# A two-layer graph network on one core: VectorE's adds and placing matrices one step ahead, edge tables two prologue steps ahead

## The chip, the cores and the metric

The kernel runs on one core of a Trainium2 chip. The core has TensorE (matmuls, PE in the profile), VectorE (DVE), ScalarE (ACT), GpSimd (POOL) and SyncE (SP, which here only issues transfers), each with its own list of instructions, and 16 DMA engines. The metric is the device time of one execution, in microseconds. Three executions of the kernel before took 2267.99, 2271.24 and 2273.07 us; the median is 2271.24 us.

## The reference

Two graph layers over 6250 nodes with 512 values each and 106250 weighted edges, sorted by their destination. `w0`, `w1` and `b` stand for the two weight matrices and the second layer's bias.

```python
def conv(h, w):                       # aggregate over the edges, with weights
    support = h @ w
    return segment_sum(support[src] * edge_weight[:, None], dst, 6250)

h = maximum(layernorm(x), 0)
x = x + conv(h, w0)
h = maximum(layernorm(x), 0)
x = x + relu(conv(h, w1) + b)
```

The last 6250 edges drawn are loops (source and destination the same node), in among the others after the sort.

## The kernel before

The matrix product and the sum over edges are exchanged: the kernel first sums the gathered rows of h for each node and then multiplies by the weights. It has a prologue and two layers.

**Prologue.** 24 steps normalise x, two tiles of 128 nodes each, and store h to memory in f16 with its remainder. Beside them the edge lists are turned into tables: for each chunk of 128 edges an index table (`idxT`), the place of each destination in a window of 42 nodes (`relT`) and the weight in three bf16 parts (`w3`). Two numbers place this work: `TABLES` is the step at which POOL starts it (`table_dst`, `table_rank`, `table_step`; VectorE's 25 pieces of `works` go two to a step from `TABLES + 2`), and `SPLIT` the step at which the turned tables are copied on ScalarE and POOL; VectorE's two `count` calls stand at `SPLIT + 4` and `SPLIT + 5`. At the end VectorE makes a flag from the counts (the general path for other graphs is not taken here), and all engines start the first layer.

**A layer** is 50 blocks of 4 groups of 4 chunks. Blocks go in pairs: one body of the loop does `m = 0` (even) and `m = 1` (odd). In one block with number `bl`, `q` counting its groups:

- POOL gathers the 16 chunks of rows (L582, 128 rows of 2 KB each). It waits for the block's indices (`s_idx`), which VectorE copies into `idx_now` one block ahead (`stage_indices`, L1020, at q = 0), and for each group for the sum four groups back (`s_sum`), whose rows buffer it takes.
- TensorE: `add_up(bl, q)` (L871) multiplies the group's rows by the matrices of weights, 8 matmuls, into bank 0 or 1. ScalarE copies the sum out (L752). `fold_up` (L889) of the group before turns it into 42 columns for each of 4 slices, in bank 4, which is one buffer: it waits until VectorE has added the fold before it (`s_add`). At q = 1 the projection of a tile of 128 finished nodes follows (`project`, L846, 8 matmuls), behind `add_up(bl, 1)` and the fold of group 0. The last body of a layer has more projections in other places.
- VectorE, in each step q: `make_hot` (L1247) for the group three further on, which waits for the sum of the group before; `add_in` (L1324), which waits for a fold (`s_fold`) and adds it to `aggT`; and a step of `finish`. In the first layer `finish_first` has step 1 at q = 1 (waits for the projection, L1200, L1202, L1205), step 2 at q = 2 (L1208, L1210, after ScalarE's L722), step 3 at q = 3 (L1215, L1218, after ScalarE's L733 and L734). In the second layer `finish_second` has L1225 and L1231.
- In the first layer alone loops that were left out of the chunks are added: five placing matrices (`place_loops`, L1294) are multiplied by a tile's loop weights at the start of the fold at q = 2 (L885, which waits for `s_place`), VectorE makes the tile's weight and two diagonals from it (`loop_weights` L1306, `diagonal` L1300), TensorE multiplies at the block's end (`loops_first` L899, `loops_second` L908), and VectorE adds the first product (`add_loops`, L1314).

Each engine takes its instructions in the order of the code; so the order is set by hand, by where a call stands in `body`. `nc.values_load_multi...` reads the four window starts `base` of a block's groups into registers; `base[k]` is that of group k of the pair.

## Time and profile before

| | us |
|---|---|
| median of three runs | 2271.24 |
| lowest and highest | 2267.99, 2273.07 |
| the profiled execution | 2264.47 |
| span of its instructions | 2262.9 |
| busy: PE / DVE / ACT / POOL | 1812.7 / 1002.5 / 513.5 / 1594.4 |
| mean granted clock of TensorE | 0.881 |

Busy is the time in which an engine works on an instruction; what an engine spends in waiting or on issuing is not in it. A stretch is given in microseconds from the start of the span. The prologue lasts to about 108 us (first gather at 108.28), the first layer's gathers to 1211.6 us, the second layer's from 1244.74 to 2244.1 us. The granted clock is a share of 2.4 GHz; it has two levels, 1.0 and 0.5, so that 0.85 means 30% of the time at the lower one.

### The profile page before, as it was taken

The page shows a single profiled execution, that of the slowest core. Times are in us where ns is not written, and L with a number is a line of the kernel's source. Part 1 is how long each engine was busy: PE and PEld are TensorE (multiplying, and loading weights), DVE is VectorE, ACT ScalarE, POOL GpSimd, SP SyncE. Part 2 cuts the span into 40 slices and gives each one's busy share as a digit, 9 for nine tenths or more (in the row PEclk, how much of TensorE's full clock was granted, in tenths as well). Part 3 has the DMA queues.
Part 4 walks back from the last instruction along what each step waited for, and adds up shares of the span by engine and source line. Part 5 has one row for each costly group of instructions (what it writes and reads, how often), then busy time and mean ns, then how long its engine had stood idle before and what let it go on. Part 6 is the DMA issues. An engine that isn't in the chain of part 4 may idle for free.

```text
span 2262.9 us, 32351 instructions
## 1 busy us (share of the span) xinstructions
PE 1812.7 (80%) x8238; PEld 1042.6 (46%) x8238; DVE 1002.5 (44%) x3261; ACT 513.5 (23%) x849; POOL 1594.4 (70%) x1682
## 2 busy tenths in 40 slices
PE   0178888888888888888888778888888888788887
PEld 0035565656565555555554334444444444444443
DVE  8764545454545454545455223333333333333333
ACT  5624222222222222222223111111111111111111
POOL 7777767666766676667663777777777777777775
PEclk9987888888888888888889789988998989989999
DMA  8687877777777777777775777777777777777776
GB/s 273 230 250 236 248 242 225 242 227 233 231 238 231 227 235 239 231 226 237 237 232 165 217 219 238 235 232 237 237 238 237 233 234 237 237 237 237 234 234 189
DMA packets 188082, 525.94 MB, mean 232 GB/s; under 512 B 32107, under 2 KB 34501, under 8 KB 188053
## 3 DMA queue, kind: packets, MB, share of 16 engines
q0 software_dynamic: 128000, 419.53, 62.6%
q1 hardware_dynamic: 60053, 106.08, 13.2%
q8 instruction: 11, 0.18, 0.0%
q14 instruction: 18, 0.15, 0.0%
HBM read 474.26 MB, written 51.20 MB: 232 GB/s over the span
## 4 chain that ended last, share of the span: by engine, by line
PE 46%; POOL 17%; issue 14%; DVE 11%; DMA 9%; DVEq 1%; ACT 1%; SPq 1%; POOLq 0%
PE ps L871 18%; POOL rows L582 17%; PE ps L889 11%; PE ps L846 9%; DMA rows<-h_dram,idx_now 9%; DVE scratch L1247 3%; PE ps L899 3%; PE ps L908 2%; DVE place L1294 1%; DVE stats L1202 1%; DVE ps L1200 1%; PE ps L885 1%; DVE aggT L1324 1%; DVE stats L999 1%; DVEq L1247 1%
## 5 line engine op out<-in xcount | busy, mean ns | idle before, releaser
L582 POOL DMA_INDIRECT rows<-h_dram,idx_now x1600 | 1515.8, 947 | 623.8 <-issue 483.7
L871 PE MATMUL ps<-rows,scratch 128*128 128x512 f16 x3200 | 948.4, 438 | 172.9 <-DMA rows<-h_dram,idx_now 169.0
L871 PEld LDWEIGHTS ps<-rows,scratch 128*128 128x128 bf16 x3200 | 324.8, 114 | 689.3 <-DMA rows<-h_dram,idx_now 332.1
L1247 DVE SCALAR_TENSOR_TENSOR scratch<-ps,relT,w 128x126 bf16<-128x126 f32 x1612 | 447.9, 339 | 388.9 <-PE ps L871 345.6
L752 ACT ACTIVATE scratch<-ps 128x512 f32<-128x512 f32 x400 | 237.9, 595 | 1369.1 <-PE ps L871 1369.1
L889 PEld LDWEIGHTS ps<-fold,scratch 128*128 128x128 f32 x3200 | 480.5, 220 | 109.7 <-issue 59.9
L889 PE MATMUL ps<-fold,scratch 128*128 128x42 f32 x3200 | 465.7, 302 | 33.8 <-DVE aggT L1324 33.8
L846 PE MATMUL ps<-wmat,scratch 128*128 128x512 f32 x752 | 350.2, 609 | 0.0
L1324 DVE TENSOR_TENSOR aggT<-aggT,ps 128x168 f32 x400 | 128.9, 322 | 248.0 <-PE ps L889 247.4
L846 PEld LDWEIGHTS ps<-wmat,scratch 128*128 128x128 f32 x752 | 137.3, 193 | 137.6 <-issue 137.6
L1225 DVE TENSOR_TENSOR ps<-ps,scratch 128x512 f32<-128x512 f32 x49 | 34.2, 699 | 310.5 <-PE ps L846 310.5
L885 PE MATMUL ps<-tile_loops,place 128*128 (+1 forms) x245 | 31.9, 177 | 131.7 <-DVE aggT L1324 131.6
L1200 DVE TENSOR_TENSOR ps<-scratch,ps 128x512 f32<-128x512 f32 x49 | 34.1, 696 | 196.7 <-PE ps L846 196.7
L885 PEld LDWEIGHTS ps<-tile_loops,place 128*128 128x128 bf16 x245 | 23.0, 99 | 160.7 <-issue 154.8
L908 PE MATMUL ps<-diag_b,scratch 128*128 128x128 f32 (+1 forms) x392 | 68.0, 331 | 7.3 <-DVE diag_b L1300 5.6
L899 PE MATMUL ps<-diag_a,xl 128*128 128x128 f32 (+1 forms) x392 | 73.1, 344 | 0.0
L722 ACT ACTIVATE std<-mv,eps 128x1 f32<-128x1 f32 x49 | 14.4, 294 | 256.1 <-DVE mv L1205 256.1
L826 PE MATMUL ps<-ident,rows 128*128 128x128 f32 x21 | 5.2, 426 | 80.5 <-DVE rows L1125 68.4
L908 PEld LDWEIGHTS ps<-diag_b,scratch 128*128 128x128 f32 (+1 forms) x392 | 64.2, 248 | 8.7 <-DVE diag_b L1300 8.7
L1294 DVE TENSOR_SCALAR place<-ps,tile_node 128x128 bf16<-128x128 f32 x245 | 67.7, 343 | 0.0
L899 PEld LDWEIGHTS ps<-diag_a,xl 128*128 128x128 f32 (+1 forms) x392 | 64.0, 247 | 0.5 <-issue 0.5
L695 ACT ACTIVATE scratch<-aggT 128x512 f32 (+1 forms) x94 | 58.8, 625 | 0.9 <-DVE aggT L1324 0.8
(114 smaller groups left out, 705.0 us busy)
## 6 DMA issues: line engine op xcount, KB each, us to landing
rows<-h_dram,idx_now POOLq DMA_INDIRECT x1600, 3.8
scratch<-in_x_dram SPq DMA_DIRECT2D x24, 512.0 KB, 4.3
h_dram<-scratch SPq DMA_DIRECT2D x24, 512.0 KB, 3.0
scratch<-in_x_dram SPq DMA_DIRECT2D x48, 256.0 KB, 4.9
xl<-in_x_dram SPq DMA_DIRECT2D x48, 256.0 KB
h_dram<-scratch SPq DMA_DIRECT2D x48, 256.0 KB, 3.6
y_dram<-scratch SPq DMA_DIRECT2D x48, 256.0 KB, 4.3
scratch<-y_dram SPq DMA_DIRECT2D x48, 256.0 KB, 6.3
```

The source lines that it names most:

```text
L582: pool.indirect_dma_start(out=rows[:, k, :], out_offset=None, in_=h_dram[l][:, :], in_offset=bass.IndirectOffsetOnAxis(ap=idx_now[:, m, k: ...
L695: act.activation(stage[:, b], aggT[:, :, bass.ds(t * P, P)], ACT.Copy).then_inc(s_stage, 1)
L752: act.activation(agg[:, q % 2, :], ps[:, q % 2, :], ACT.Copy).then_inc(s_evac, 1)
L846: last = nc.tensor.matmul(ps[:, 6 + b, :], sums(k), wmat[:, l, k, :], start=(k == 0), stop=(k == KD - 1))
L871: last = nc.tensor.matmul(ps[:, q % 2, :], hot3[:, q, c, :], rows[:, q * GC + c, part_ * D:(part_ + 1) * D], start=(c == 0 and part_ == 0) ...
L885: nc.tensor.matmul(slot_sum, place[:, j, :], tile_loops[:, bass.ds(u, 1), j, :].rearrange("p t a -> p (t a)"), start=(j == 0), stop=(j == ...
L889: last = nc.tensor.matmul(ps[:, 4, k * WIN:(k + 1) * WIN], agg[:, q % 2, k * P:(k + 1) * P], fold[:, :], start=True, stop=True)
L899: last = nc.tensor.matmul(loop_sum[:, k * P:(k + 1) * P], xl[0:n, k * P:(k + 1) * P], diag_a[0:n, :], start=True, stop=True)
L908: last = nc.tensor.matmul(loop_next[:, k * P:(k + 1) * P], ht[0:n, b, k * P:(k + 1) * P], diag_b[0:n, :], start=True, stop=True)
L1247: last = nc.vector.scalar_tensor_tensor(out=hot3[:, q, k, 0:3 * WIN].rearrange("p (a j) -> p a j", a=3), in0=places, scalar=relT[:, bass.d ...
L1294: last = nc.vector.tensor_scalar(place[:, j, :], offsets[:, DROP - 1 - j:DROP - 1 - j + P], tile_node[:, bass.ds(u, 1)], None, ALU.is_equal)
L1324: nc.vector.tensor_tensor(cols, cols, ps[:, 4, 0:KD * WIN].rearrange("p (k j) -> p k j", k=KD), ALU.add).then_inc(s_add, 1)
```

## The change

Four edits, all in where calls stand.

1. `k = m * GB + q - 1` in place of `- 2`: in step q VectorE adds the fold of the group before, not of the one before that. The loop's tail then has one add left over instead of two. With it `loop_weights` moves from q = 3 to q = 2, still ahead of the add of the same fold.
2. `add_loops` waits for one more add, which is already behind it in the order.
3. `place_loops` moves from the end of step q = 1 to step q = 0, behind the copy of indices.
4. `TABLES` from 4 to 2 and `SPLIT` from 18 to 16.

```diff
--- before.py
+++ after.py
@@ -61,7 +61,7 @@
     ROUNDS = STEPS // XB
     WHOLE = E // P
     GEN = WHOLE + 1
-    TABLES, SPLIT = 4, 18
+    TABLES, SPLIT = 2, 16
     assert ROUNDS * XB == STEPS and ROUNDS == 6 and STEPS * LN == TILES - 1
     assert TILES % 2 and LATE == 3 and BLOCKS % 2 == 0 and LAG == 4 and BLOCKS == TILES + 1
     assert N < 8192 and NAT * R <= 1024 and BLOCK * LAG * NODES_PER_ROW + FAR + 2 * WIN < FIRST
@@ -1342,29 +1342,28 @@
                                 skip_runtime_bounds_check_because="dst names nodes of the graph")[1]
                             for q in range(GB):
                                 make_hot(l, bl * GB + q + AHEAD, (q + AHEAD) % GB)
-                                k = m * GB + q - 2
-                                if l == 0 and q == 3 and not (begin and m == 0):
+                                k = m * GB + q - 1
+                                if l == 0 and q == 2 and not (begin and m == 0):
                                     loop_weights(bl - 1, bl * GB + 1)
                                 if k >= 0:
                                     add_in(2 * i + k // GB, k % GB, base[k])
                                 if l == 0 and q == 0 and not begin:
-                                    add_loops(bl - 2, GB * bl - (1 if m else 0))
+                                    add_loops(bl - 2, GB * bl)
                                 if l == 0 and begin and m and q == 0:
                                     loop_tables()
                                 if q == 0:
 
                                     stage_indices(l, bl + 1, 1 - m)
+                                if l == 0 and q == 0 and not (begin and m == 0):
+                                    place_loops(bl - 1)
                                 if last and m:
 
                                     ending(*((TILES - 4, q + 1) if q < 3 else (TILES - 3, 1)))
                                 elif take and q:
                                     finish(l, n, m, m, 16 * (i - LAG // 2 + 1),
                                            None if first else 16 * (i - LAG // 2), (q,))
-                                if l == 0 and q == 1 and not (begin and m == 0):
-                                    place_loops(bl - 1)
                                 if l == 0 and take and q == 2:
                                     diagonal(diag_b, t, s_lb, s_db)
-                        add_in(2 * i + 1, GB - 2, base[2 * GB - 2])
                         if last:
                             ending(TILES - 3, 2)
                         add_in(2 * i + 1, GB - 1, base[2 * GB - 1])
```

Every engine keeps the same instructions; TensorE's list is the same to the row. On VectorE, in an even block of the first layer that has a tile (`m = 0`; aggT is the table of sums, place the five placing matrices, scratch the matrices of weights, tile_projected the semaphore of the projection, group_folded that of the fold), from the copy of indices on, stood before:

```order
L1020 COPY idx_now<-idxT 128x16 [waits first_loops_added]
L1247 SCALAR_TENSOR_TENSOR scratch<-ps,relT,w 128x126 [waits group_summed]
L1247 SCALAR_TENSOR_TENSOR scratch<-ps,relT,w 128x126 x3
L1200 TENSOR_TENSOR ps<-scratch,ps 128x512 [waits tile_loaded00,tile_projected]
L1202 BN_STATS stats<-ps 128x6 [waits residual_added]
L1205 BN_AGGR mv<-stats 128x2 [waits tile_halves]
L1294 TENSOR_SCALAR place<-ps,tile_node 128x128 x5
L1247 SCALAR_TENSOR_TENSOR scratch<-ps,relT,w 128x126 [waits group_summed]
L1247 SCALAR_TENSOR_TENSOR scratch<-ps,relT,w 128x126 x3
L1324 ISA [waits group_added,group_folded]
L1324 TENSOR_TENSOR aggT<-aggT,ps 128x4x42
L1208 RECIPROCAL rstd<-std 128x1 [waits tile_std]
```

and stands now at the same place:

```order
L1020 COPY idx_now<-idxT 128x16 [waits first_loops_added]
L1294 TENSOR_SCALAR place<-ps,tile_node 128x128 x5
L1247 SCALAR_TENSOR_TENSOR scratch<-ps,relT,w 128x126 [waits group_summed]
L1247 SCALAR_TENSOR_TENSOR scratch<-ps,relT,w 128x126 x3
L1324 ISA [waits group_added,group_folded]
L1324 TENSOR_TENSOR aggT<-aggT,ps 128x4x42
L1200 TENSOR_TENSOR ps<-scratch,ps 128x512 [waits tile_loaded00,tile_projected]
L1202 BN_STATS stats<-ps 128x6 [waits residual_added]
L1205 BN_AGGR mv<-stats 128x2 [waits tile_halves]
L1247 SCALAR_TENSOR_TENSOR scratch<-ps,relT,w 128x126 [waits group_summed]
L1247 SCALAR_TENSOR_TENSOR scratch<-ps,relT,w 128x126 x3
L1306 TENSOR_REDUCE loop_w<-ps 128x1 [waits group_folded]
```

The add has moved from two steps behind the row that waits for the projection (L1200) to ahead of it, and the placing matrices to ahead of both; the reduction of the loop weights, which waits for the next fold, has come up from the step behind.

On VectorE one step further in the same block, from the step of the tile's shift at q = 2 on, before (rstd, std and shift are the tile's normalisation, diag_a and diag_b the two diagonals):

```order
L1208 RECIPROCAL rstd<-std 128x1 [waits tile_std]
L1210 SCALAR_TENSOR_TENSOR shift<-mv,rstd 128x1 [waits tile_rstd]
L1300 TENSOR_SCALAR diag_b<-ident,loop_w 128x128 [waits second_loops_product]
L1247 SCALAR_TENSOR_TENSOR scratch<-ps,relT,w 128x126 [waits group_summed]
L1247 SCALAR_TENSOR_TENSOR scratch<-ps,relT,w 128x126 x3
L1306 TENSOR_REDUCE loop_w<-ps 128x1 [waits group_folded]
L1300 TENSOR_SCALAR diag_a<-ident,loop_w 128x128 [waits first_loops_product,tile_loop_weights]
```

and now:

```order
L1306 TENSOR_REDUCE loop_w<-ps 128x1 [waits group_folded]
L1300 TENSOR_SCALAR diag_a<-ident,loop_w 128x128 [waits first_loops_product,tile_loop_weights]
L1324 ISA [waits group_added,group_folded]
L1324 TENSOR_TENSOR aggT<-aggT,ps 128x4x42
L1208 RECIPROCAL rstd<-std 128x1 [waits tile_std]
L1210 SCALAR_TENSOR_TENSOR shift<-mv,rstd 128x1 [waits tile_rstd]
L1300 TENSOR_SCALAR diag_b<-ident,loop_w 128x128 [waits second_loops_product]
```

The tile's shift stood ahead of the wait for the fold of q = 1 and stands behind it now.

On VectorE at q = 0 of the odd block (`m = 1`), from the load of the window starts on, before:

```order
L1339 TENSOR_LOAD base_i
L1247 SCALAR_TENSOR_TENSOR scratch<-ps,relT,w 128x126 [waits group_summed]
L1247 SCALAR_TENSOR_TENSOR scratch<-ps,relT,w 128x126 x3
L1324 ISA [waits group_added,group_folded]
L1324 TENSOR_TENSOR aggT<-aggT,ps 128x4x42
L1314 TENSOR_TENSOR aggT<-aggT,ps 128x4x128 [waits group_added,first_loops_product]
L1020 COPY idx_now<-idxT 128x16 [waits first_loops_added]
L1247 SCALAR_TENSOR_TENSOR scratch<-ps,relT,w 128x126 [waits group_summed]
```

and now:

```order
L1339 TENSOR_LOAD base_i
L1247 SCALAR_TENSOR_TENSOR scratch<-ps,relT,w 128x126 [waits group_summed]
L1247 SCALAR_TENSOR_TENSOR scratch<-ps,relT,w 128x126 x3
L1324 ISA [waits group_added,group_folded]
L1324 TENSOR_TENSOR aggT<-aggT,ps 128x4x42
L1314 TENSOR_TENSOR aggT<-aggT,ps 128x4x128 [waits group_added,first_loops_product]
L1020 COPY idx_now<-idxT 128x16 [waits first_loops_added]
L1294 TENSOR_SCALAR place<-ps,tile_node 128x128 x5
```

The rows up to the copy read the same, but the add is now that of the block before's last group, whose fold TensorE does behind the first sum of this block; it was that of the group before.

## Rows read from the trace of the kernel before

**Rows 1.** Busy time by stretch, engines from PE to POOL, clock, DMA, GB/s

```profile
130.80:1191.90 1061.10, 918.21 (x4364) 581.70 (x4364) 530.21 (x1757) 281.02 (x462) 726.92 (x768) 0.85 0.76 234
...
1244.70:2262.90 1018.20, 833.65 (x3608) 426.90 (x3608) 336.76 (x1149) 145.66 (x250) 756.01 (x800) 0.90 0.77 231
...
240.00:300.00 60.00, 51.17 (x264) 31.53 (x262) 31.10 (x102) 15.82 (x29) 44.52 (x48) 0.92 0.83 259
```

**Rows 2.** Timeline of POOL: start us, length us, instruction, idle before

```profile
1210.67 0.95 POOL L582 DMA_INDIRECT rows<-h_dram,idx_now  x1 [0.30 <-issue]
1244.74 0.94 POOL L582 DMA_INDIRECT rows<-h_dram,idx_now  x1 [33.13 <-issue]
...
2243.11 0.94 POOL L582 DMA_INDIRECT rows<-h_dram,idx_now  x1 [0.30 <-issue]
```

**Rows 3.** First layer: POOL's group (busy, idle), then waits (us, times, longest)

```profile
L582 POOL DMA_INDIRECT rows<-h_dram,idx_now x768 | 726.9, 947 | 333.0 <-issue 214.5 <-DVE idx_now L1020 69.8 <-PE ps L871 48.8
...
POOL rows L582 <- DVE idx_now L1020: 69.8, 27, 4.9
PE ps L885 <- DVE aggT L1324: 128.9, 44, 3.0
POOL rows L582 <- PE ps L871: 48.8, 44, 2.7
```

**Rows 4.** Timeline of TensorE's matmuls in one even block, number 26

```profile
700.00 3.68 PE L846 MATMUL ps<-wmat,scratch 128*128 128x512 f32 x8
...
703.52 1.89 PE L871 MATMUL ps<-rows,scratch 128*128 128x512 f16 x8
...
708.44 0.67 PE L885 MATMUL ps<-tile_loops,place 128*128 x5 [3.03 <-DVE aggT L1324]
...
709.87 3.53 PE L871 MATMUL ps<-rows,scratch 128*128 128x512 f16 x8
```

**Rows 5.** Timeline of VectorE and ScalarE in the same block

```profile
703.82 0.70 DVE L1200 TENSOR_TENSOR ps<-scratch,ps 128x512 f32<-128x512 f32 x1 [3.18 <-PE ps L846]
...
707.86 0.32 DVE L1324 TENSOR_TENSOR aggT<-aggT,ps 128x168 f32 x1
...
708.28 0.16 DVE L1210 SCALAR_TENSOR_TENSOR shift<-mv,rstd 128x1 f32<-128x1 f32 x1
...
708.62 0.78 ACT L733 ACTIVATE scratch<-ps,shift,rstd 128x512 f32<-128x512 f32 x1 [1.53 <-DVE shift L1210]
```

**Rows 6.** Chain of waits there: start us, us, what

```profile
714.27 0.96 PE ps L899 x8
...
716.13 1.73 PE ps L871 x8
717.86 0.82 PE ps L889 x8
```

**Rows 7.** Timeline of index copy and of POOL's first gather of two blocks

```profile
716.33 0.17 DVE L1020 COPY idx_now<-idxT 128x16 int32 x1 [0.16 <-DVE aggT L1314]
...
720.24 0.95 POOL L582 DMA_INDIRECT rows<-h_dram,idx_now  x1 [0.30 <-issue]
...
742.21 0.94 POOL L582 DMA_INDIRECT rows<-h_dram,idx_now  x1 [2.27 <-DVE idx_now L1020]
```

**Rows 8.** Timeline of TensorE at the end of each layer

```profile
1229.40 1.10 PE L846 MATMUL ps<-wmat,aggT 128*128 128x512 f32 x2 [1.51 <-DVE aggT L1314]
...
2247.70 0.98 PE L889 MATMUL ps<-fold,scratch 128*128 128x42 f32 x8
```

**Rows 9.** Prologue: VectorE's group L1011, then the timeline of its end

```profile
L1011 DVE SCALAR_TENSOR_TENSOR shift<-mv,rstd 128x2 f32<-128x2 f32 (+1 forms) x25 | 9.0, 361 | 0.9
...
103.39 1.15 POOL L488 TENSOR_TENSOR scratch<-wmat,scratch 128x512 f16<-128x512 f32 x1
...
105.35 0.14 DVE L1050 CAST flag_i<-flag_f 1x1 int32<-1x1 f32 x1
...
108.28 1.13 POOL L582 DMA_INDIRECT rows<-h_dram,idx_now  x1 [3.74 <-issue]
```

## The prediction, made before the changed kernel was run

> **What bounds the kernel now.** I read the stretches first. GpSimd (POOL) gathers 100 blocks of 16 chunks, 50 for each layer, and each layer is one stretch. In layer 1 its gathers start 1.2495 us apart: (2243.11 - 1244.74) / 799 = 1.2495 [rows 2], so a block takes 16 x 1.2495 = 19.99 us, and the reader is to see that this stretch has no slack on POOL: a gather of 0.95 us and a fixed 0.30 us, over and over. That is the floor of this design. In layer 0 the stretch from the first gather of its second block to the first of its last, 130.8 to 1191.9, holds 768 gathers, 48 blocks [rows 3], in 1061.1 us: 22.11 us each [rows 1]. The floor would be 48 x 19.99 = 959.6 us. So 101.5 us of layer 0 are lost by POOL waiting, and nothing else in the kernel can give as much.
>
> The table of waits of that stretch says for what POOL waits [rows 3]: 69.8 us for the staged indices, 48.8 us for TensorE's sums, which free the rows buffer (each entry has the fixed 0.30 us in it). So TensorE is late there, and POOL, which runs at most four groups ahead, is held. The same table has TensorE's own wait: 128.9 us at L885, 44 times 2.93 us, on VectorE's add of L1324. Busy time says the rest [rows 1]: TensorE is busy 918.21 of 1061.10 us; 918.2 and 128.9 leave 14 us, waits on the first blocks' rows. TensorE bounds layer 0, at 19.13 us of work a block plus 2.7 us of waiting averaged over all 48 (2.93 in the 44 that have a tile).
>
> Where the 2.93 us come from is seen in one block [rows 4, 5]. The projection (L846) starts at 700.00 and ends at 703.68; TensorE sums one more group (703.52, 1.89 us) and then stands for 3.03 us, until 708.44. Its fold needs bank 4 emptied, by the add of the group before, which was folded ahead of the projection. VectorE could have added it then, but in its order the step behind the projection stands first: it waits for the projection, starts L1200 at 703.82, then the statistics, five placing matrices, four matrices of weights, and only at 707.86 comes the add, done at 708.18. And the group that follows the idle time takes 3.53 us for the same eight matmuls that took 1.89: the granted clock is at the lower of its two levels, as it is for 30% of this stretch (mean 0.85), against 20% of layer 1 (0.90) [rows 1].
>
> **The change, part by part.**
> *The add one step ahead.* The same adds, the same count. In step q=1 VectorE now waits for the fold of q=0, which TensorE does ahead of the projection, adds (0.32 us), and only then waits for the projection. By 703.5 in the block shown the add is long done, and the fold behind the next sum finds its bank free: 44 x 2.93 = 128.9 us leave TensorE's row of work. Then 918.2 us of busy time in 48 blocks are left, 19.13 us a block, under POOL's 19.99. The bound passes to POOL, and the gain is not 128.9 but what POOL loses now: 1061.1 - 959.6 = **101.5 us**. That holds even if none of the low clock comes back.
> What the added waits hold: at q=2 the fold of q=1 is waited for before rstd and shift (L1208, L1210), which ScalarE's two activations need (0.78 us each), which the second loop product needs. Today shift stands before that fold. After the fold VectorE has a reduction, diag_a and the add, then shift: about 1.3 us (0.16, 0.29, 0.32, 0.15, 0.16 and gaps; 708.28 against 707.86 shows the pace), then 1.55 us on ScalarE: 2.9 to 3.0 us. TensorE meanwhile has a sum of 1.73, a fold of 0.82 and the first loop product of 0.96, 3.51 us at the high clock [rows 6]. Hidden, by 0.5 us; more where it waits for rows. Cost 0; bounds 0 and 44 x 0.5 = 22 us.
> *Indices.* In odd blocks q=0 has an add ahead of the staging of indices, and waits for a fold that TensorE does behind a whole sum. The copy stood at 716.33; it would come after the fold of 717.86 to 718.68, the add and L1314: about 720.0, 3.7 us later, where POOL's next block began at 720.24 [rows 7]. In a stretch bound by TensorE that cover of 0.2 us is thin. Bound by POOL it is wide: TensorE then trails the gathers by some 4.6 us (last gather of layer 1 at 2243.11, fold of its sum at 2247.70 [rows 8]), so the first group of a block, whose last gather starts 3.75 us after its first, is summed 8 to 9 us after the block's gathers began, the index is staged 4 us later, and POOL asks for it at 20. In even blocks the order to the staging is as before; they lose 2.0 us now (742.21, a wait of 2.27 with the fixed 0.30 in it), and that goes because TensorE is no longer late. Cost 0; bounds 0 and 24 x 2.0 = 47 us.
> *Placing matrices at q=0.* A part of the 4 us that lie between L1200 and L1324 [rows 5], moved ahead of two sets of weights that are used three groups on. They leave the path behind the projection; the projection of 3.68 us and a sum stand between them and the fold that reads them. Cost 0; if they delayed the index copy they would belong to rival (b), but they stand behind it.
> *Layer 1.* It has the add one step ahead too, but POOL is the bound there. Gain 0 of 998 us, bounds 0 and 0: its 799 steps leave nothing to win, and its adds have the cover of the floor.
> *The passage to layer 1.* The last gather of layer 0 starts at 1210.67, the last two projections at 1229.40: 18.73 us, since TensorE is late. When it trails POOL as in layer 1, that is 4.59 us to the fold [rows 8], 0.82 for it, 0.96 for each of two loop products, and from there 2.49 as now (a fold of 0.98 and an idle 1.51): 9.8 us, 9 less. A few matmuls at the low clock may cost 1 us of it. I take **-8 us**, bounds -9 and -4. What follows to the first gather of layer 1 (15.3 us) stays.
> *The prologue.* Table work starts two steps earlier and every piece keeps its place beside the others; two plain normalisation steps stand at the end instead of before it. The end is set by the last POOL row (L488 at 103.39, 1.15 us) and the store behind it; the flag is made at 105.35, with 3 us until the first gather, at 108.28 [rows 9], so flag and counts have cover. What can change is how often VectorE and POOL hold each other up: L1011 takes 361 ns in the mean over 25 where its like, L1210, takes 160 [rows 5, 9]: 5.0 us in all. Value **-0.5 us**, bounds -5 and +5.
> The Trainium skill ("SBUF — State Buffer", section "SBUF: two separate sides") says that VectorE and GpSimd take one pair of ports in turn, and the one that comes second stands still for the whole instruction. L1011 at 361 ns agrees. By that rule moving the table work removes no collision, it only moves them, and the prologue term would be 0 instead of -0.5.
>
> **Sum.** -101.5 - 8 - 0.5 = -110 us. Against the profiled execution (2264.47 us, span 2262.9) that is 2154.5 us. The median of the runs is 2271.24, 6.8 us above that execution; -110 from the median gives 2161 us. I predict **2161 us** for the median.
>
> **Rivals.**
> (a) *TensorE stays the bound of layer 0.* For: 19.13 us of work against 19.99 is a margin of 0.86 us only, and its clock might sink with more waits for rows. Against: at the high clock a block is 4 x (1.73 + 0.82) + 3.68 + 0.67 + 2 x 0.96 = 16.5 us [rows 4, 6]; the idle 3 us precede the slow group in each block, and in the windows of 240 to 300 us POOL issued 48 gathers in 60 us, its floor, with a clock of 0.92 and 259 GB/s [rows 1]. If it lost 1.5 us more a block: (19.13 + 1.5) x 48 = 990, gain 71 and 5 in the passage: 2195 us.
> The Trainium skill ("TensorE: Matmul & The Clock Gate", section "HAM oscillation — how this bites in real kernels") says that an array left idle falls to half its clock and the next matmuls run cold. The trace agrees: 3.53 us after the 3.03 us of idling, 1.89 before. By that rule the work left is nearer to 18.5 us (16.5, and 2 for a fifth of the block at half rate, layer 1's share) than to 19.13, which speaks against (a).
> (b) *The indices are still late in every second block.* If VectorE's way from the fold to the copy keeps 2.0 us of POOL's wait in 24 blocks: 47 us less gain, 2208 us. Against it is the cover of 8 us worked out above.
> (c) *Slower: the wait moves to the second loop product.* The chain fold, add, shift, two activations, second loop product is now in TensorE's row. It has 3.5 us of cover and needs 3.0. If nothing of it were hidden (ScalarE busy with the copy of a sum and with L710 in front of the pair, VectorE's weights in between), TensorE would wait 3.5 us in place of 2.93: (3.5 - 2.93) x 44 = +25 us, 2296 us. It decides from 2.93 us uncovered a block. Against: ScalarE has that sum's copy and L710 done before, since they wait only for the sum ahead of the fold.
> (d) *No change:* another add or matrix takes the place of the one moved, for the same 2.9 us: 2271 us. I find none in the order: each fold's add now stands within 0.5 us behind its fold.
>
> **How the numbers follow.** Forecast 0.80, (a) 0.09, (b) 0.05, (c) 0.03, (d) 0.03. The forecast's own range is 2150 to 2178: the passage and prologue bounds, a part of the 22 us, and the few us between medians. (a) is taken in up to 2195. Range 2148 to 2195. About 0.2% (4.5 us) is what can be told from no change: faster 0.94, same 0.03, slower 0.03.
>
> **What would show it.** Right: L885's wait on L1324 is gone; gathers of layer 0 start 1.25 us apart nearly everywhere, 48 blocks in about 960 us; TensorE waits for rows (DMA) in layer 0 as in layer 1, with a clock near 0.9; moved bytes near 259 GB/s there; the last projections of layer 0 start about 10 us after its last gather; layer 1 keeps 998 us; first gather near 108 us. Wrong: POOL waits on idx_now or on L871 for more than 10 us in layer 0; L908 waits for ScalarE or for diag_b; the gathers slow down beyond 1.25 us with the denser traffic; or the first gather comes later than 113 us.

## The result, and the profile of the changed kernel

Four executions of the changed kernel took 2173.89 to 2176.87 us, median **2175.55 us**; four of the kernel before, on the same chip, 2267.99 to 2273.07, median 2271.09. The ratio is 0.958, with a 95% interval of 0.9564 to 0.9597: 95.5 us less. The forecast was 2161 us, 110 less: some 14.6 us too low, with the time inside its range. The profiled execution took 2173.89 us.

The page of the changed kernel, its span and busy times, the groups of POOL's gathers and of TensorE's sums (busy, mean ns of one, idle before and its releaser):

```profile
span 2172.3 us, 32351 instructions
...
PE 1759.3 (81%) x8238; PEld 985.8 (45%) x8238; DVE 1012.1 (47%) x3261; ACT 508.1 (23%) x849; POOL 1596.3 (73%) x1682
...
L582 POOL DMA_INDIRECT rows<-h_dram,idx_now x1600 | 1517.7, 949 | 528.7 <-issue 498.8
L871 PE MATMUL ps<-rows,scratch 128*128 128x512 f16 x3200 | 927.6, 422 | 281.0 <-DMA rows<-h_dram,idx_now 276.3
```

The waits of POOL in 130 to 1110 us, then those of TensorE in the 48 blocks (us, times, longest):

```profile
POOL rows L582 <- issue: 220.9, 725, 0.3
POOL rows L582 <- PE ps L871: 9.1, 30, 0.3
POOL rows L582 <- DVE idx_now L1020: 8.2, 27, 0.3
...
PE ps L871 <- DMA rows<-h_dram,idx_now: 117.0, 105, 3.8
PE ps L885 <- DVE aggT L1324: 1.3, 1, 1.3
```

Against [rows 3] the bound has changed hands. POOL's longest wait is now the fixed 0.3 us between two gathers; the entries for the index copy and for the sums are that same 0.3 us under another name. TensorE's 44 waits of 2.93 us at L885 are down to one of 1.3, and it waits for rows instead.

Busy time by stretch: the 48 blocks, the passage, layer 1 (PE, PEld, DVE, ACT, POOL, then clock, DMA share, GB/s):

```profile
131.20:1094.30 963.10, 843.58 (x4385) 507.22 (x4384) 530.75 (x1768) 276.86 (x463) 729.13 (x768) 0.91 0.83 258
1094.30:1152.20 57.90, 46.03 (x197) 27.14 (x196) 28.06 (x82) 15.95 (x28) 15.19 (x17) 0.82 0.43 137
1152.20:2172.30 1020.10, 850.71 (x3604) 442.79 (x3602) 348.66 (x1149) 145.48 (x249) 756.16 (x800) 0.87 0.77 231
```

The 768 gathers took 1061.1 us [rows 1] and take 963.1. TensorE's busy time there fell from 918 to 844 us for the same matmuls: its mean clock rose from 0.85 to 0.91. The middle row holds the passage, which did not go as forecast; its clock is 0.82.

From the starts of the gathers the two profiled executions divide so:

| stage, us | before | after | difference | forecast |
|---|---|---|---|---|
| to the first gather | 108.28 | 109.14 | +0.86 | -0.5 |
| layer 0, block 0 | 22.56 | 22.05 | -0.51 | 0 |
| layer 0, blocks 1 to 48 | 1061.08 | 963.12 | -97.96 | -101.5 |
| its last block, to its last gather | 18.75 | 18.76 | 0 | 0 |
| passage: last gather to layer 1's first | 34.07 | 39.08 | **+5.01** | **-8** |
| layer 1, first to last gather | 998.37 | 998.63 | +0.26 | 0 |
| last gather to the end | 19.79 | 21.52 | +1.73 | 0 |

The sum is -90.6 us, that of the spans. It is some 5 us less than the medians give, since the profiled execution of the kernel before lay 6.6 us under its median and that of the changed kernel 1.7. Of the 19.4 us by which the forecast gain is above this sum, 13.0 lie in the passage.

An odd block of the changed kernel, number 29 (counted from 0), on TensorE and VectorE:

```profile
701.40 0.98 PE L889 MATMUL ps<-fold,scratch 128*128 128x42 f32 x8
...
702.53 0.33 DVE L1324 TENSOR_TENSOR aggT<-aggT,ps 128x168 f32 x1 [1.82 <-PE ps L889]
...
703.93 0.17 DVE L1020 COPY idx_now<-idxT 128x16 int32 x1 [0.16 <-DVE aggT L1314]
...
704.04 1.38 DVE L1294 TENSOR_SCALAR place<-ps,tile_node 128x128 bf16<-128x128 f32 x5
704.55 0.84 PE L871 MATMUL ps<-rows,scratch 128*128 128x512 f16 x2 [1.73 <-DMA rows<-h_dram,idx_now]
...
709.41 6.46 PE L846 MATMUL ps<-wmat,scratch 128*128 128x512 f32 x8
709.76 0.33 DVE L1324 TENSOR_TENSOR aggT<-aggT,ps 128x168 f32 x1 [3.31 <-PE ps L889]
...
715.91 0.70 DVE L1200 TENSOR_TENSOR ps<-scratch,ps 128x512 f32<-128x512 f32 x1 [5.82 <-PE ps L846]
...
717.44 0.27 PE L885 MATMUL ps<-tile_loops,place 128*128 x5
```

The add at 709.76 is done while the projection runs, and the fold's first rows (L885, 717.44) start without a wait. TensorE, which now waits for rows, does this projection at the lower clock, 6.46 us in place of 3.68 [rows 4], and it costs nothing: POOL goes on at its pace, since it is held back by nothing here. The index copy at 703.93 comes 11.2 us after the block's gathers began (692.75) and is asked for at 712.75: 8.8 us of cover.

### The profile page after: what moved, and what is told of

It reads as the page before. It is cut to its first block, busy times and chain, and to the rows that moved or that the text cites. A ratio compares the mean times of both kernels' runs of the same rounds, so it can differ in the third digit from the quotient of the medians.

```text
span 2172.3 us, 32351 instructions
## 1 busy us (share of the span) xinstructions
PE 1759.3 (81%) x8238; PEld 985.8 (45%) x8238; DVE 1012.1 (47%) x3261; ACT 508.1 (23%) x849; POOL 1596.3 (73%) x1682
## 4 chain that ended last, share of the span: by engine, by line
PE 29%; POOL 28%; issue 21%; DMA 15%; DVE 5%; ACT 1%; DVEq 1%; SPq 0%; POOLq 0%; ACTq 0%
POOL rows L582 28%; DMA rows<-h_dram,idx_now 15%; PE ps L871 12%; PE ps L846 9%; PE ps L889 6%; DVE stats L999 1%; PE ps L899 1%; PE ps L908 1%; DVE scratch L1247 0%; DVE aggT L1314 0%; ACT wmat L646 0%; DVE aggT L1324 0%; DVE rows L1125 0%; DVE scratch L1017 0%; DMA h_dram<-scratch 0%
## 5 line engine op out<-in xcount | busy, mean ns | idle before, releaser
L871 PE MATMUL ps<-rows,scratch 128*128 128x512 f16 x3200 | 927.6, 422 | 281.0 <-DMA rows<-h_dram,idx_now 276.3
L871 PEld LDWEIGHTS ps<-rows,scratch 128*128 128x128 bf16 x3200 | 298.6, 108 | 801.1 <-DMA rows<-h_dram,idx_now 478.6
L889 PEld LDWEIGHTS ps<-fold,scratch 128*128 128x128 f32 x3200 | 463.4, 212 | 76.0 <-issue 19.0
L889 PE MATMUL ps<-fold,scratch 128*128 128x42 f32 x3200 | 441.9, 292 | 15.4 <-DVE aggT L1324 15.4
L1324 DVE TENSOR_TENSOR aggT<-aggT,ps 128x168 f32 x400 | 131.2, 328 | 645.1 <-PE ps L889 645.0
L846 PE MATMUL ps<-wmat,scratch 128*128 128x512 f32 x752 | 397.3, 677 | 3.3 <-ACT scratch L695 3.3
L846 PEld LDWEIGHTS ps<-wmat,scratch 128*128 128x128 f32 x752 | 156.5, 219 | 169.8 <-issue 166.3
L1200 DVE TENSOR_TENSOR ps<-scratch,ps 128x512 f32<-128x512 f32 x49 | 34.1, 696 | 175.7 <-PE ps L846 175.7
L1225 DVE TENSOR_TENSOR ps<-ps,scratch 128x512 f32<-128x512 f32 x49 | 34.3, 699 | 154.5 <-PE ps L846 154.5
L722 ACT ACTIVATE std<-mv,eps 128x1 f32<-128x1 f32 x49 | 14.4, 295 | 317.8 <-DVE mv L1205 317.8
L908 PE MATMUL ps<-diag_b,scratch 128*128 128x128 f32 (+1 forms) x392 | 54.8, 285 | 7.3 <-DVE diag_b L1300 5.6
L695 ACT ACTIVATE scratch<-aggT 128x512 f32 (+1 forms) x94 | 59.2, 629 | 0.7 <-DVE aggT L1324 0.7
L899 PE MATMUL ps<-diag_a,xl 128*128 128x128 f32 (+1 forms) x392 | 55.7, 285 | 0.0
L908 PEld LDWEIGHTS ps<-diag_b,scratch 128*128 128x128 f32 (+1 forms) x392 | 50.1, 200 | 8.7 <-DVE diag_b L1300 8.7
L899 PEld LDWEIGHTS ps<-diag_a,xl 128*128 128x128 f32 (+1 forms) x392 | 47.8, 192 | 0.5 <-issue 0.5
L733 ACT ACTIVATE scratch<-ps,shift,rstd 128x512 f32<-128x512 f32 x49 | 38.1, 777 | 37.6 <-DVE shift L1210 37.6
L492 POOL TENSOR_TENSOR scratch<-wmat,scratch 128x512 f16<-128x512 f32 x24 | 32.1, 1336 | 19.7 <-DVE scratch L1017 19.7
```

Source lines behind the costliest of these rows:

```text
L695: act.activation(stage[:, b], aggT[:, :, bass.ds(t * P, P)], ACT.Copy).then_inc(s_stage, 1)
L733: act.activation(ht[:, b, :], ps[:, bank, :], ACT.Relu, bias=shift[:, b, 0:1], scale=rstd[:, b, 0:1])
L846: last = nc.tensor.matmul(ps[:, 6 + b, :], sums(k), wmat[:, l, k, :], start=(k == 0), stop=(k == KD - 1))
L871: last = nc.tensor.matmul(ps[:, q % 2, :], hot3[:, q, c, :], rows[:, q * GC + c, part_ * D:(part_ + 1) * D], start=(c == 0 and part_ == 0) ...
L889: last = nc.tensor.matmul(ps[:, 4, k * WIN:(k + 1) * WIN], agg[:, q % 2, k * P:(k + 1) * P], fold[:, :], start=True, stop=True)
L899: last = nc.tensor.matmul(loop_sum[:, k * P:(k + 1) * P], xl[0:n, k * P:(k + 1) * P], diag_a[0:n, :], start=True, stop=True)
```

## The passage, read in the trace

The timeline of the last block of layer 0 in the changed kernel, VectorE, ScalarE and TensorE, from its first add on:

```profile
1110.33 0.33 DVE L1324 TENSOR_TENSOR aggT<-aggT,ps 128x168 f32 x1 [6.00 <-PE ps L889]
...
1111.58 1.38 DVE L1294 TENSOR_SCALAR place<-ps,tile_node 128x128 bf16<-128x128 f32 x5
...
1112.87 0.68 DVE L1200 TENSOR_TENSOR ps<-scratch,ps 128x512 f32<-128x512 f32 x1
...
1114.44 0.18 DVE L1205 BATCH_NORM_AGGREGATE mv<-stats 128x2 f32<-128x6 f32 x1 [0.15 <-DVE stats L1202]
...
1114.66 0.29 ACT L722 ACTIVATE std<-mv,eps 128x1 f32<-128x1 f32 x1 [4.16 <-DVE mv L1205]
1114.86 0.61 ACT L695 ACTIVATE scratch<-aggT 128x512 f32<-128x512 f32 x1
...
1115.52 6.51 PE L846 MATMUL ps<-wmat,scratch 128*128 128x512 f32 x8 [2.78 <-ACT scratch L695]
...
1132.15 10.15 PE L846 MATMUL ps<-wmat,aggT 128*128 128x512 f32 x16 [2.13 <-DVE aggT L1314]
```

In the kernel before, the same two steps (the copy that stages the tile, and its projection):

```profile
1214.46 0.63 ACT L695 ACTIVATE scratch<-aggT 128x512 f32<-128x512 f32 x1
...
1216.22 3.68 PE L846 MATMUL ps<-wmat,scratch 128*128 128x512 f32 x8
```

In the last body of a layer there are projections of three tiles instead of two, and at step q=0 of its odd block VectorE also does the step behind a projection. ScalarE's order there is: std (L722), which waits for that step, and only behind it the copy (L695) that stages the next tile for TensorE. In the changed kernel two things stand ahead of VectorE's step that did not before: the add, which now waits for a fold behind the group's sum (6.00 us of idle time in front of it; before, VectorE stood idle for 3.86 us there, for the loop product), and the five placing matrices (1.38). The staging waits for the chain, TensorE for the staging (2.78), and it then runs at the lower clock: 6.51 us where 3.68 stood, and 10.15 for the final 16 matmuls. Before the change TensorE was behind anyway and the copy was early enough: 1216.22 has no wait. The chain of waits shows one thing more behind them, the store of h that layer 1's gathers wait for. Of the changed kernel, then of the kernel before:

```profile
1132.15 10.16 PE ps L846 x16
...
1147.42 3.58 DMA h_dram<-scratch
1151.38 0.77 issue
1152.15 0.95 POOL rows L582
```

```profile
1241.63 1.97 DMA h_dram<-scratch
```

In the profiled executions of all eleven kernels below, too, this store takes 1.97 to 2.00 us, also where its surroundings are those of the changed kernel. So 1.6 of the +5.0 us of the passage look like the chance of one execution.

The rest is a reading of one trace; the runs below try it.

## Experiments

Each was timed against the kernel before on the same chip: e1 to e4 on one chip (kernel before 2273.62 us), e5 to e8 on a second (2270.34), e9 to e11 on a third (2272.17). The changed kernel itself was timed on another occasion (kernel before 2271.09), so differences of a few us to it are to be read by the ratios. Stages are those of one profiled execution.

**e1_place_back: the change without the moved placing matrices.**

```diff
-                                if l == 0 and q == 0 and not (begin and m == 0):
-                                    place_loops(bl - 1)
 ...
+                                if l == 0 and q == 1 and not (begin and m == 0):
+                                    place_loops(bl - 1)
```

> The changed kernel with the placing matrices back behind the tile's step at q = 1 (edits 1, 2 and 4 stay). The fold behind the projection then waits for the placing matrices: from L1200 0.7 + 0.7 + 0.2 us and gaps, then 1.4 us of L1294, so about 1.5 us a block where the kernel before waited 2.93. Theory A (the wait is VectorE's queue behind the projection, and TensorE's busy time a block stays near the 19.1 us of the kernel before): 19.1 + 1.5 = 20.6 us a block, 48 blocks in 989 us, time about 2201 us. Theory B (a shorter idle gives back most of the low clock, busy time falls to the 17.6 us of the changed kernel): 19.1 us a block is under the 20.0 us of the gathers, 48 blocks in 960 to 965 us, time about 2176 us.

**e2_adds_only: the adds alone** (as e1_place_back, and `TABLES, SPLIT = 4, 18`).

> Edits 1 and 2 alone: adds one step ahead; placing matrices and table work as before. As the run before but for the prologue: theory A 2200 us, theory B 2175 us. First gather at 108.3 us as in the kernel before, against 109.1 us with the tables early. If the adds alone were all of the effect, the first layer's 48 blocks take 963 us; if the placing matrices are as large a part, they take up to 989 us.

**e3_place_only: the placing matrices alone**, in the kernel before.

```diff
+                                if l == 0 and q == 0 and not (begin and m == 0):
+                                    place_loops(bl - 1)
 ...
-                                if l == 0 and q == 1 and not (begin and m == 0):
-                                    place_loops(bl - 1)
```

> Edit 3 alone: placing matrices at q = 0, adds as before. The wait at L885 falls by the 1.4 us of L1294, from 2.93 to about 1.5 us. Theory A: 20.6 us a block, 48 blocks in 989 us, time about 2199 us. Theory B (clock comes back): the gathers bound it, about 963 us and 2173 us. If the adds are all of the effect: no change, 2271 us.

| | median, us | ratio to before, interval | blocks 1 to 48 | passage |
|---|---|---|---|---|
| changed kernel | 2175.55 | 0.958 (0.9564 to 0.9597) | 963.1 | 39.1 |
| e1_place_back | 2176.61 | 0.9572 (0.9545 to 0.96) | 968.1 | 33.7 |
| e2_adds_only | 2174.1 | 0.9556 (0.9529 to 0.9583) | 968.3 | 34.3 |
| e3_place_only | 2169.5 | 0.9541 (0.9515 to 0.9567) | 965.0 | 28.0 |

TensorE's waits in 131 to 1094 us, of e1_place_back, then of e3_place_only:

```profile
PE ps L885 <- DVE place L1294: 78.7, 45, 3.1
PE ps L871 <- DMA rows<-h_dram,idx_now: 21.5, 28, 2.4
```

```profile
PE ps L885 <- ACT scratch L752: 79.6, 43, 1.9
PE ps L871 <- DMA rows<-h_dram,idx_now: 17.7, 25, 1.6
```

and one block of e3_place_only, ScalarE, VectorE and TensorE:

```profile
715.96 0.58 ACT L752 ACTIVATE scratch<-ps 128x512 f32<-128x512 f32 x1
...
716.93 0.32 DVE L1324 TENSOR_TENSOR aggT<-aggT,ps 128x168 f32 x1
...
717.46 0.70 PE L885 MATMUL ps<-tile_loops,place 128*128 x5 [1.80 <-ACT scratch L752]
```

What the table of waits calls ScalarE's copy was done at 716.54, the add at 717.25, and TensorE starts 0.2 us later: it is the add that is waited for, now with 1.38 us less in front of it. So each part alone leaves a wait of 1.75 to 1.85 us where 2.93 stood (78.7 / 45; 79.6 / 43): the saving of one is not added to that of the other, because both stood in one chain. Yet each alone brings nearly all of layer 0's gain, 965 to 968 us against 963. By counting waits alone this is more than can be: 44 waits shortened by 1.1 us are some 50 us. The rest is TensorE's busy time: 862.47 us in e1_place_back and 860.00 in e3_place_only over the 963.1 us from 131.2, where it was 918 in 1061, at a clock of 0.90 for 0.85. TensorE came under POOL's floor with the wait only shortened. The expectation that the clock comes back held; the one that counted only the waits, near 2200 us, fell.

And the placing matrices alone came out lowest of the four (2169.5), with a passage of 28 us and not 34 or 39: it is the adds that are dear at the end of the layer. By the whole time this is a lead and no more, for the interval of e3_place_only overlaps those of the other three.

**e4_tables_only: the tables alone.**

```diff
-    TABLES, SPLIT = 4, 18
+    TABLES, SPLIT = 2, 16
```

> Edit 4 alone: table work two steps earlier. The trace of the changed kernel has the first gather 0.9 us later than the kernel before (109.14 against 108.28), so about +0.9 us, 2272 us. If the prologue's early start were worth what I took for it: -0.5 us. Both layers unchanged: 48 blocks of the first layer in 1061 us.

Measured 2273.2 us, ratio 0.9989 (0.9976 to 1.0003): no change. Its profiled execution was the longest of ten (2278.05 us), with 48 blocks in 1065.2 us and a passage of 36.87, in an order that is that of the kernel before: such are the differences between single executions. Its first gather is at 109.08, as in the changed kernel, where before has 108.28. The four kernels with old tables and a changed order (e2, e3, e9 and e10) have it at 107.4 to 107.7, all those with the new tables at 108.9 to 109.1. So this edit brings the first gather 0.6 to 1.7 us later; why the kernel before, with the old tables too, lies 0.6 to 0.9 us above those four is not shown. The step is seen in the last POOL row of the prologue (L488), which starts at 104.26 in the changed kernel where it stood at 103.39 [rows 9].

**e5_stage_first: in the last block ScalarE stages the tile ahead of its std.** Nothing else differs from the changed kernel; the lines from there on have numbers higher by 2.

```diff
                                 act.activation(agg[:, q % 2, :], ps[:, q % 2, :], ACT.Copy).then_inc(s_evac, 1)
+                                if last and (m, q) == (1, 0):
+                                    stage_tile(n + 1, 1 - m, t + 1, START + l * GROUPS + GB * bl)
 ...
-                                if last and (m, q) in ((0, 2), (1, 0)):
+                                if last and (m, q) == (0, 2):
```

> The changed kernel; in the last block of a layer ScalarE stages the next tile (L695) right behind the copy of the first sum, ahead of the tile's std (L722), which waits for VectorE's L1205. In the changed kernel TensorE waits 2.78 us for L695 there and then projects at the low clock (6.51 us for what takes 3.68), and the last 16 matmuls take 10.15 us where they took 7.10. Theory A (that wait is what makes the passage long, the low clock follows from it): the wait is 0, the projection takes 3.7 us, the passage falls from 39.1 by 2.8 to 8.7 us: time 2167 to 2173 us. Theory B (TensorE is late in the last block for its three projections anyway and would wait elsewhere): passage 38 to 39 us, time 2175 us.

2163.83 us, ratio 0.9529 (0.9505 to 0.9552): 11.7 us under the changed kernel (0.958, from 0.9564), by one call moved, and 8 us under the two kernels of the same chip that leave the call where it was (e7 and e8 below, 2171.9 and 2172.1). The passage takes 27.53 us, a gain beyond the 8.7 us that theory A allowed. ScalarE's std and TensorE's two projections in it:

```profile
1110.44 3.68 PE L848 MATMUL ps<-wmat,scratch 128*128 128x512 f32 x8
...
1112.53 0.29 ACT L722 ACTIVATE std<-mv,eps 128x1 f32<-128x1 f32 x1 [2.85 <-DVE mv L1207]
...
1124.24 8.64 PE L848 MATMUL ps<-wmat,aggT 128*128 128x512 f32 x16 [2.13 <-DVE aggT L1316]
```

The projection has no wait and runs at the high clock. It starts 3.15 us ahead of the last gather (1113.59), where it started 2.45 behind it (1115.52 against 1113.07); the last gather to the last projections is 10.65 us, and was 19.08. The passages differ by 11.55 us: 2.95 in front of the projection (2.78 of them the wait), 2.83 by its clock, 1.51 by the clock of the final 16, 1.60 by the store of h, and 2.65 by which TensorE lay further behind the gathers even before that place. The last part can't come from the moved call, the store's is probably the chance named above, and that the 1.51 us follow from the call is not shown. So the trace explains 5.8 us of the passage, of 8 to 11.7 in the medians; the rest stays open, though every execution is faster (2161.65 to 2165.51, against 2173.89 to 2176.87).

Over all kernels with full rows and the changed order the wait for the staged tile parts the passages. The fourth column goes from VectorE's first add in the last odd block (1110.33 in the changed kernel) to the final 16, the fifth from the last gather to the final 16:

| wait in front of the last odd block's projection, us | that projection, us | final 16, us | add to final 16, us | last gather to final 16, us | passage, us |
|---|---|---|---|---|---|
| none: e5, e9, e10 | 3.68 in each | 8.64, 7.11, 8.80 | 16.04, 16.04, 15.42 | 10.7, 13.6, 10.1 | 27.5, 28.9, 27.1 |
| none: e3, adds as before | 3.68 | 7.10 | another order | 12.6 | 28.0 |
| 1.5: e1, e2, e6 | 3.70, 3.70, 5.40 | 10.15, 8.70, 7.11 | 17.75, 17.73, 19.42 | 15.3, 17.4, 16.9 | 33.7, 34.3, 32.2 |
| 2.8: changed kernel | 6.51 | 10.15 | 21.82 | 19.1 | 39.1 |
| 1.9, 2.6: e8, e7, with more matmuls | 5.21, 6.71 | 8.80, 7.10 | 21.68, 22.25 | 19.4, 20.1 | 36.4, 35.4 |

The fourth column is the cleanest evidence. It is 16.04 us without the wait, and in every kernel without more matmuls what lies above that is the wait and the low clock of the projection behind it, to within 0.2 us: 5.78 us in the changed kernel, of 2.78 and 2.83; 3.38 in e6, of 1.49 and 1.72; 1.7 in e1 and e2, of 1.5 and 0.02. So the staged tile costs the changed kernel 5.6 us. The last column holds three things more that the order doesn't set: where TensorE stands against the gathers (that add starts 0.3 to 5.4 us ahead of the last gather), the clock of the final 16, and the late store. Such scatter is in the kernel before and e4 too, whose order there is the same: 34.07 and 36.87 us. So the wait for the staged tile is the main reason that the runs show for a passage that did not get shorter, and it is not the whole of it.

The final 16 matmuls vary for themselves. The idle time just ahead of them is 2.13 or 2.14 us in e1, e2, e5, e6, e9 and the changed kernel, and they take 7.11 to 10.15 us; of e1 and of e9:

```profile
1133.20 10.15 PE L846 MATMUL ps<-wmat,aggT 128*128 128x512 f32 x16 [2.14 <-DVE aggT L1314]
```

```profile
1129.56 7.11 PE L848 MATMUL ps<-wmat,aggT 128*128 128x512 f32 x16 [2.13 <-DVE aggT L1316]
```

**e6_place_late: in the last block the placing matrices stand behind the tile's step.**

```diff
-                                if l == 0 and q == 0 and not (begin and m == 0):
+                                if l == 0 and q == 0 and not (begin and m == 0) and not (last and m):
                                     place_loops(bl - 1)
 ...
+                                if l == 0 and q == 0 and last and m:
+                                    place_loops(bl - 1)
```

> The changed kernel; in the last block of the first layer the placing matrices stand behind the tile's step (L1200, L1202, L1205) as in the kernel before; everywhere else they stay at q = 0. TensorE's wait for L695 falls from 2.78 by the 1.3 us of the five L1294 to about 1.5 us, as in the runs with the placing matrices at their old place. Theory A: passage 39.1 less 1.3, and what the clock gives, up to 33.7 us as in those runs: time 2170 to 2174 us. Theory B: no change, 2175 us.

2165.61 us, ratio 0.9536 (0.9509 to 0.9562); passage 32.2 us. The wait for the staged tile is 1.49 us and was 2.78: less by 1.29, where 1.38 us were moved. What is left is as in e1_place_back and e2_adds_only (1.51 and 1.49), which share the moved add with it; e3_place_only, without it, has no wait there. The passage is 6.9 us shorter, more than was expected, but only a part of that is the moved work: 1.29 us of waiting and 1.11 by the projection (5.40 us for 6.51). The other parts, 3.04 by the final matmuls (7.11 for 10.15) and 1.60 by the store of h, vary in kernels with the same order there, and nothing shows that they follow from this edit. The time is below the 2170 to 2174 us of theory A, and its interval ends just under that of the changed kernel.

**e7_fill1 and e8_fill4: more work for TensorE**, one or four matmuls (`range(1)` or `range(4)`) ahead of each group's sum in layer 0, which the sum's own first matmul then overwrites.

```diff
                             pe.wait_ge(s_rows[q * GC + c], 16 * (l * BLOCKS + bl + 1))
+                            if l == 0 and c == 0:
+                                for _ in range(1):
+                                    nc.tensor.matmul(ps[:, q % 2, :], hot3[:, q, c, :], rows[:, q * GC, 0:D],
+                                                     start=True, stop=True)
```

> The changed kernel with one matmul of 128x512 f16 more for each group of the first layer, written into the sum's bank ahead of the sum, which overwrites it: 4 x 0.22 = 0.9 us of TensorE a block. Theory A (the gathers bound the first layer at 20.0 us a block, TensorE has 17.6 us of work): 18.5 us, nothing changes in the 48 blocks, 963 us; at most 1 us in the last block; time 2176 us. Theory B (TensorE is still the bound, just under the gathers' pace): 48 x 0.9 = 43 us more, 2218 us.

> The changed kernel with four such matmuls for each group of the first layer: 16 x 0.22 = 3.5 us a block. Theory A (TensorE's busy time is 17.6 us a block and its clock stays at 0.91): 21.0 us a block against 20.0 us, 48 blocks in 1010 us, time about 2225 us. Theory B (a busier TensorE is granted the high clock nearly always: 16.5 + 3.5 = 20.0 us): 48 blocks in 960 to 975 us, time 2178 to 2190 us.

2171.86 us (0.9559, 0.9536 to 0.9583) and 2172.1 us (0.9561, 0.9538 to 0.9584): neither is slower than the changed kernel (0.958), nor can either be told from it; 48 blocks take 968.0 and 965.3 us. The 48 blocks of e8_fill4, by its busy time:

```profile
131.20:1094.30 963.10, 920.82 (x5136) 548.81 (x5135) 537.64 (x1767) 284.14 (x462) 729.71 (x767) 0.99 0.82 257
```

About 750 matmuls more, and TensorE is busy 77 us longer, 19.2 us a block. At a high clock a group's sum takes 1.89 us for 8, so 16 matmuls are 3.5 to 3.8 us a block, up to 180 us in all; more than half of it is paid by the clock, which is granted at 0.99 now and was at 0.91 (0.92 with one matmul). Theory B's clock and 48 blocks held; its time, from 2178 us, was too high. With 920.82 us of work TensorE has as much as before the change (918.21 [rows 1]) and keeps up with POOL. What made the kernel before slow was not its work but its work and a stall in series.

**e9_adds_place_stage and e10_end_add: what is left over.** e9 is e5_stage_first with the tables as before. e10 has also the last adds of the body ahead of the last tile's step:

```diff
+                        add_in(2 * i + 1, GB - 1, base[2 * GB - 1])
+                        if l == 0 and last:
+                            add_loops(TILES - 1, GROUPS)
                         if last:
                             ending(TILES - 3, 2)
-                        add_in(2 * i + 1, GB - 1, base[2 * GB - 1])
-                        if l == 0 and last:
-                            add_loops(TILES - 1, GROUPS)
```

> Edits 1 to 3 with the tables as before (TABLES, SPLIT = 4, 18), and in the last block ScalarE stages the tile ahead of its std, as in e5_stage_first (2163.83 us, first gather 108.93). If the tables of edit 4 really delay the first gather (108.93 with them, 107.6 in the two kernels without), the first gather comes near 107.6 and the time is 2162.5, at or under 2163. If the first gather was chance, it stays near 108.9 and the time 2163.8. Passage in both: 27.5.

> As e9_adds_place_stage, and at the end of the last body VectorE adds the last fold, and in layer 0 the last loop product, ahead of the last tile's step instead of behind it. Theory: the last 16 projection matmuls of each layer wait for these adds, and what stands in front of them on VectorE is only 0.3 us long, so the passage falls by 0.3 to 1.5 us (27.5 to 26.0 to 27.2), time about 2162. Rival: the tile's step then comes late for what follows it, and the passage stays or grows, 2163 to 2165.

2164.48 us (0.9523, 0.9507 to 0.9539) and 2163.03 us (0.9518, 0.9503 to 0.9533). The first gather is at 107.43 and 107.69, as expected without edit 4, but in the time the microsecond isn't seen against e5_stage_first (0.9529): three kernels within 1.5 us, which their intervals don't part. The wait in front of the final 16 matmuls fell from 2.13 to 1.51 us and the passage from 28.93 to 27.13; only 0.6 us of that is the wait, and in the median e10 is not told from e9. All three beat both kernels that this study began with; against the changed kernel they save 11 to 12.5 us.

**e11_half_rows: half the bytes.** Each gather of the changed kernel moves 128 rows of 1 KB, and TensorE multiplies that half twice; the remainders are left out, and other rows are read.

```diff
-                                        out=rows[:, k, :], out_offset=None, in_=h_dram[l][:, :],
+                                        out=rows[:, k, 0:D], out_offset=None, in_=h_dram[l].rearrange("n (a d) -> (n a) d", a=2),
 ...
-                                    rows[:, q * GC + c, part_ * D:(part_ + 1) * D],
+                                    rows[:, q * GC + c, 0:D],
```

> The changed kernel with every gather moving 128 rows of 1 KB in place of 2 KB, and TensorE multiplying the half that came twice: the remainders are left out and other rows are read. Theory A: the 1.25 us from one gather to the next, which bounds both layers, is POOL's own time for an instruction of 128 rows, whatever they hold: layer 0 stays at 963 us for 48 blocks, layer 1 near 998, the time at 2170 to 2176, and only the landing is quicker. Rival B: the transfers hold POOL back (moved 258 GB/s, DMA share 0.83): the pace falls with the bytes, to TensorE's 16.5 to 18 us a block in layer 0, some 100 us less in layer 0 and more in layer 1, 2000 us or below.

2167.04 us, ratio 0.9543 (0.9523 to 0.9564), somewhat below the 2170 to 2176 of theory A and far from rival B's 2000. Its 48 blocks by busy time, and POOL in it:

```profile
131.20:1094.30 963.10, 830.09 (x4384) 487.87 (x4384) 532.88 (x1768) 276.50 (x463) 730.10 (x766) 0.93 0.50 153
```

```profile
699.64 0.95 POOL L582 DMA_INDIRECT rows<-h_dram,idx_now  x1 [0.30 <-issue]
700.89 0.95 POOL L582 DMA_INDIRECT rows<-h_dram,idx_now  x1 [0.30 <-issue]
```

At 153 GB/s in place of 258 the pace is the same 1.25 us: 48 blocks take 966.2 us, layer 1 998.66. The floor is POOL's own time for a gather of 128 rows, not the transfers; what is quicker is the landing (2.8 us in the median in place of 3.8). The 8.5 us under the changed kernel lie in the passage, 28.66 us. It has the wait for the staged tile too (2.72 us) and yet a short passage: before that wait TensorE is 5.9 us ahead of the last gather (fold at 1110.23, gather at 1116.13), where it was 1.3 ahead with full rows. The earlier landing seems to give back what the wait takes.

## Why the prediction came out as it did

**The main term** was forecast at -101.5 and was -98.0. Its mechanism held: the add is done during the projection, L885's wait is gone, POOL runs at its 1.25 us, TensorE waits for rows. What the 3.5 us are: the 48 blocks stand at 20.06 us where the floor was put at 19.99, most within 0.1 us of 20.0, eight with 0.2 to 0.5 us more, in places that differ from one execution to another. It is a floor with a small scatter: 963.1 to 968.3 us in the eleven kernels in which POOL bounds layer 0.

**The two zero terms** stood. The shift chain had its cover: after the fold that ends at 718.63 the shift is made at 719.78, and in the 48 blocks no wait of L908 appears among TensorE's waits. The index copy had 8.8 us, forecast at 8.

**Rival (a)**, TensorE still the bound, was given 0.09 on the ground that 19.13 us of work a block leave a margin of 0.86 and the clock might sink. It did not sink: work fell to 17.57 us a block (843.58 / 48), below even the 18.5 that the prediction had as its second estimate; e8_fill4 shows that even 19.2 us would have done. The Trainium skill ("TensorE: Matmul & The Clock Gate", section "HAM oscillation — how this bites in real kernels") says that TensorE is throttled again after idling and starts its next work cold; the trace agrees, with a mean clock of 0.91 where it was 0.85 once the waits of 2.93 us had gone. Rivals (b), (c) and (d) fell with the waits quoted.

**The step that failed is the passage**: -8 forecast, bounds -9 and -4, +5.0 measured, and +3.4 without the one late store. The prediction reasoned that "when it trails POOL as in layer 1", TensorE would reach the last projections 9.8 us after the last gather. That mechanism exists: e5_stage_first, without the wait, has 10.65 us, and a passage shorter by 6.5 than before. But the prediction looked only at folds and projections, the rows on TensorE, and not at who feeds the projection of the last odd block, though their order there is in the code: the add behind a fold, the placing matrices, the step, std, the staging. In the main term it had walked this very chain for an ordinary block. The last body was taken for one more ordinary block, and it has a tile's step at q=0, behind the two things that the change put there. The first part of the passage was then 19.08 us where 9.8 was forecast. The second, "15.3 us stays", was 20.0: 3.05 for the clock (10.15 us for 7.10), where 1 us had been allowed, and 1.6 for the store. These two are scatter as far as the runs show, 7.1 to 10.15 us for the same 16 matmuls and a store that was late once. Of the 9.3 us by which the first part was longer than forecast, 5.6 are the wait and its low clock; for the other 3.7 TensorE stood further behind the gathers than was taken: without the wait e9_adds_place_stage still has 13.6 us, e5_stage_first 10.7. What sets that place from one kernel to the next stays open. The chances had no rival for this: each was about the repeated blocks.

**The prologue**, -0.5 forecast, +0.86 measured, and +0.6 to +1.7 by the kernels with and without edit 4. The sign was wrong, the size within the bounds. The guess rested on VectorE's and POOL's hold-ups at L1011; these are what they were (352 ns in the changed kernel, 361 before, 361 in e4_tables_only). The Trainium skill ("SBUF — State Buffer", section "SBUF: two separate sides") says that VectorE, with two inputs in SBUF, and a GpSimd instruction that reads SBUF take the shared ports in turn, the later one standing still. The prediction drew from it that moving work removes no collision; the unchanged time of L1011 agrees, and the 0 would have been nearer. What moved the first gather is another term: the last POOL row comes 0.87 us later.

**The last 1.7 us**, behind the last gather of layer 1, are clock again: the final 16 projection matmuls take 8.82 us where they took 7.13, behind the same 0.52 us of idling. Over the kernels this stage lies between 19.7 and 23.0 us, without order by their edits (e5 20.7, e6 19.7, e1 23.0), so it is scatter, for which the forecast had no term.

## What to carry to other kernels

Where a change makes a loop's engines keep pace, walk its chain through the last pass and the tail as well, for every engine: these have their own order, and a delay there is no longer hidden behind an engine that was late anyway. When the bottleneck engine has a stall in each pass, find what stands in one row with it; to shorten the stall by a part may be enough to get under the next floor, and the parts that do it do not add up. Where a copy feeds the next matmul, see whether it can stand ahead of what waits for another engine, as in e5_stage_first.

## What the runs showed of the hardware

- **Work can be free, and idle time can be paid twice.** One or four extra matmuls ahead of each group's sum cost no time that can be told, while the granted clock rose from 0.91 to 0.92 and 0.99. The projection of the last odd block takes 3.68 us in all six kernels in which TensorE doesn't wait for it, 3.70, 3.70 and 5.40 behind 1.5 us of idling, and 5.2 to 6.7 behind 1.9 to 2.8 us. The same idle time does not always cost the same: behind 2.13 us the final 16 matmuls took 7.11, 8.64 and 10.15 us in three kernels.
- **A gather of 128 rows costs POOL the same for 1 KB rows as for 2 KB rows**: 0.95 us and a fixed 0.30, at 153 and at 258 GB/s. With 1600 gathers in a row of 1.25 us each, this is the floor of the design, 2000 us of 2163. No run here has fewer gathers, or gathers of another number of rows.
- **The name in a table of waits is that of one candidate.** In e3_place_only it was ScalarE's copy, done 0.9 us earlier; the timeline named the add.
